# Moving the low half of the transposed probabilities from GpSimd to VectorE, with the queues around it reordered

## The chip, the cores and the metric

The kernel runs on one core of a Trainium2 chip. The metric is the device time of the whole program in microseconds, the median of several runs. The core has five engines with a queue of instructions each: TensorE (PE, matmuls), VectorE (DVE), ScalarE (ACT), GpSimd (POOL) and SyncE (SP), which here only issues DMAs. They meet through semaphores.

## What is computed

One perceiver block on 64 sequences of 32 tokens (512 numbers each), with a context of 257 rows for each sequence. It has three stages with residuals: cross attention with 16 heads of 64, an attention among the heads of one token, and a gated MLP. The change touches cross attention alone:

```python
x = x + xattn(layernorm(x), ctx)      # the stage the change touches
x = x + attn(layernorm(x))
x = x + ffn(layernorm(x))

# xattn, cut to what matters (x: 64 x 32 x 512, context: 64 x 257 x 512)
xn = layernorm(x) * gamma + beta
q = (xn @ w_q).reshape(B, 32, 16, 64)
k, v = split(context @ w_kv)           # each 16 heads of 64
scores = einsum('bqhd,bkhd->bhqk', q * 64 ** -0.5, k)
attn = softmax(scores)
out = einsum('bhqk,bkhd->bqhd', attn, v).reshape(B, 32, 1024)
out = (out @ w_out + b_out) * tanh(gate)
```

## The kernel before, in words

Queries are projected first. Cross attention then never forms keys or values for the whole context: it folds the key weights into the queries (`fold_pair`, L573), multiplies the folded queries by the context (`score_tile`, L593), mixes the context by the probabilities (`mix_chunk`, L611), and multiplies the mix by the value weights (`out_half`, L625). Each matmul operand is held as a high part (rounded) and a low part (the rest), and each product is three matmuls (L83 to L85).

One turn of the loop treats four sequences, called batches 0 to 3 (`GB = 4`); 16 turns do all 64, of which 15 stand in a hardware loop (turns 0 to 14) and the last one behind it. All 16 heads of a batch give 512 rows, in four tiles. A turn on TensorE is, in this order: scores of batch 1, mix of batch 0, scores of 2 and 3, mix of 1, three folds for the next turn, mix of 2, three folds, mix of 3, half of the output, two folds, scores of batch 0 of the next turn, the other half of the output.

Between the scores and the mix of a batch, a tile goes through this chain: `row_max` (DVE, L686), `exps` (ACT, L836), `invert` (DVE, the reciprocal of the sum, L691), `normalise` (POOL, L519), `turn_tiles` (DVE transposes, L695), `exchange` (four DMAs on SP into `prob_T`, L414), `high_probs` (ACT, two halves `pT_hi`, L846), `low_probs` (POOL, two halves `pT_lo` = `prob_T` - `pT_hi`, L528). The mix is four chunks of six matmuls; chunk c writes PSUM bank 6 or 7 in turn, and `keep_mix` (DVE, L713) copies it out, so chunk c waits for the copy of chunk c - 2. The first chunk waits for `pT_lo`.

The context comes in twice, as rows (`raw_n`) and transposed (`raw_T`). ACT rounds each (`high_n`, L830, `high_T`, L824) and POOL takes the difference (`low_n`, L514, `low_T`, L509), which also frees the raw buffer for the next load on SP. Each engine runs its list in the written order: `turn` of `sync` (L447), `gpsimd` (L534), `tensor` (L644), `vector` (L740), `scalar` (L873). In names such as `split(2, 0)` and `copy(1, 1)` below, the first number is the batch and the second the half, the tile or the chunk.

Of the kernel before, what the change touches and what calls it, by code (L numbers as in the profile page):

```python
# [323 lines left out]
def cross_attention(nc, ctx, ps, ident, hw, ahead, ctx_nat, ctx_T, last_T, q_dram, v_dram, o_hi, o_lo, identity, heads):  # L324
# [81 lines left out]
    def sync(sp, first_loads):  # L406
# [40 lines left out]
        def turn(t, more):  # L447
# [4 lines left out]
            exchange(t, 1)  # L452
            sp.wait_ge(nlo_done.sem, nlo_done.at(t, 2))
            load_n(t, 2)
            if more:
                sp.wait_ge(Tlo_done.sem, Tlo_done.at(t, 4))
                load_T(t, 4)
            else:
                load_w(range(PAIRS // 2 + 1))
            exchange(t, 2)  # L460
            sp.wait_ge(nlo_done.sem, nlo_done.at(t, 3))
            load_n(t, 3)
            if not more:
                load_w(range(PAIRS // 2 + 1, PAIRS + 2))
            exchange(t, 3)
            if more:
                sp.wait_ge(nlo_done.sem, nlo_done.at(t, 4))
                load_n(t, 4)
                for b in range(5, GB + 3):
                    sp.wait_ge(Tlo_done.sem, Tlo_done.at(t, b))  # L470
                    load_T(t, b)
# [36 lines left out]
    def gpsimd(pool, first_bias):  # L508
# [19 lines left out]
        def low_probs(t, b):  # L528
            for k in range(KT):
                pool.wait_ge(pT_hi.sem, pT_hi.at(t, b * KT + k + 1))  # L530
                pool.tensor_tensor(pT[b % 2][1][:, k, :], prob_T[:, k, :], f32(pT[b % 2][0][:, k, :]), ALU.subtract)\  # L531
                    .then_inc(pT_lo.sem, 1)

        def turn(t, more):  # L534
            low_probs(t, 0)
            normalise(t, 1)
            low_n(t, 1)
            low_T(t, 3)
            low_probs(t, 1)
            normalise(t, 2)  # L540
            low_n(t, 2)
            normalise(t, 3)
            low_probs(t, 2)
            low_n(t, 3)
            if more:
                low_T(t, 4)
            low_probs(t, 3)
            if more:
                low_T(t, 5)
                normalise(t, GB)  # L550
                low_n(t, GB)
                low_T(t, GB + 2)
            else:
                pool.wait_ge(scores_ready.sem, scores_ready.at(t, GB * TILES))
                w_low(pool, range(0, 16, 2))
                first_bias()
                w_low(pool, range(16, PIECES, 2))
# [127 lines left out]
    def vector(dve, first_bias):  # L685
# [9 lines left out]
        def turn_tiles(t, b, tiles):  # L695
            if b > 0:
                dve.wait_ge(pT_lo.sem, pT_lo.at(t, KT * b))
# [5 lines left out]
        def first_softmax(t, b):  # L703
# [7 lines left out]
            turn_tiles(t, b, (2, 3))  # L711

# [27 lines left out]
        def turn(t, more):  # L740
# [4 lines left out]
            invert(t, 1, 1)  # L745
            row_max(t, 1, 3)
            invert(t, 1, 2)
            invert(t, 1, 3)
            keep_mix(t, 0, 0)
            turn_tiles(t, 1, (0,))  # L750
            keep_mix(t, 0, 1)
            turn_tiles(t, 1, (1, 2, 3))
            keep_mix(t, 0, 2)
            keep_mix(t, 0, 3)
# [3 lines left out]
            invert(t, 2, 0)  # L758
            row_max(t, 2, 2)
# [16 lines left out]
            keep_mix(t, 1, 0)  # L776
            keep_mix(t, 1, 1)
            keep_mix(t, 1, 2)
            keep_mix(t, 1, 3)
            turn_tiles(t, 3, range(TILES))  # L780
# [4 lines left out]
            keep_mix(t, 2, 1)  # L785
            if more:
                low_fold(t, 1, 2)
            keep_mix(t, 2, 2)
            keep_mix(t, 2, 3)
# [3 lines left out]
            for c in range(DC):  # L793
                keep_mix(t, 3, c)
                if more and c == 1:
# [27 lines left out]
    def scalar(act, first_tanh):  # L823
# [49 lines left out]
        def turn(t, more):  # L873
            exps(t, 1, (0,))
            high_probs(t, 0)
            exps(t, 1, (1, 2, 3))
# [11 lines left out]
            if more:  # L888
                for j in range(3):
                    high_fold(t, 1, j)  # L890
            high_probs(t, 3)
            if more:
                for j in range(3, 6):
                    high_fold(t, 1, j)
                high_T(t, 5)
# [948 lines left out]
```

## Time and profile before

| | us |
|---|---|
| median of 3 runs | 1861.36 (1859.09 to 1863.79) |
| the profiled execution, device time | 1861.36 |
| its span, first to last instruction | 1859.6 |
| PE busy in the span | 1811.5 |
| one turn of the loop | 63.4 |

The span is 1.8 us shorter than the device time of the same execution. The loop of cross attention runs from about 153 to 1107 us of the span, its last turn to about 1160; the head attention and the MLP follow. The granted clock of TensorE is 1.00 (2.4 GHz) nearly everywhere; a few stretches stand at 0.50 (1.2 GHz). A timeline row has its start, its duration, the engine, the line and the operation; a duration that covers several instructions has their number behind it. The duration of a TensorE matmul is modelled, so what TensorE loses is read from the starts.

### The profile page before, as it was taken

What the parts mean: (1) busy time and instruction counts of PE and PEld (TensorE: products, weight loads), DVE (VectorE), ACT (ScalarE), POOL (GpSimd) and SP (SyncE); (2) the same over time, 40 slices, a digit from 0 to 9 for tenths busy, and PEclk for the clock granted to TensorE, in tenths of its full rate; (3) what the DMA queues carried; (4) which work ended last, traced back from release to release, by engine and by line L of the source; (5) the groups of instructions that cost most, each with busy time, mean ns of one, the idle gap of its engine ahead of it and who ended that gap; (6) DMA issues with size and microseconds to landing.
All of it is one profiled execution on the core that took longest, in us unless ns stands there. A gap on an engine that the chain in (4) does not pass through costs nothing.

```text
span 1859.6 us, 36507 instructions
## 1 busy us (share of the span) xinstructions
PE 1811.5 (97%) x13584; PEld 1554.0 (84%) x13584; DVE 1060.6 (57%) x2143; ACT 662.6 (36%) x1356; POOL 715.5 (38%) x674
## 2 busy tenths in 40 slices
PE   5988999999999999999999998999999999999999
PEld 4868888988998898889888987788887778888887
DVE  6614665566556655665665555788889743333322
ACT  3234445444545454454445444411111411111111
POOL 3015557555755665576557557421111000000000
PEclk9998999999999999999999999999999999999999
DMA  7324445444543544355445447533241411010100
GB/s 250 125 95 109 114 113 147 117 119 120 139 128 98 139 125 128 98 147 136 113 113 147 117 117 214 154 98 102 84 142 46 148 34 68 1 68 0 44 1 23
DMA packets 236118, 199.16 MB, mean 107 GB/s; under 512 B 12768, under 2 KB 193376, under 8 KB 236064
## 3 DMA queue, kind: packets, MB, share of 16 engines
q1 hardware_dynamic: 231632, 189.78, 35.7%
q10 hardware_dynamic: 4432, 8.65, 1.3%
q8 instruction: 36, 0.59, 0.1%
q14 instruction: 18, 0.15, 0.0%
HBM read 131.01 MB, written 33.82 MB: 89 GB/s over the span
## 4 chain that ended last, share of the span: by engine, by line
PE 56%; POOL 16%; issue 12%; DVE 5%; DMA 2%; SPq 1%; ACT 1%; POOLq 0%; ACTq 0%; DVEq 0%
PE s_ps L83 15%; PE s_ps L84 14%; PE s_ps L85 14%; POOL x_prob L522 5%; POOL x_pT_lo L531 5%; PE s_ps L581 4%; POOL w_cT_lo L511 4%; PE s_ps L633 3%; DVE w_space_lo L722 2%; POOL x_cn_lo L516 2%; PE s_ps L1357 1%; DVE x_blocks L700 1%; PE s_ps L1368 1%; PE s_ps L640 1%; DMA x_prob_T<-x_blocks 1%
## 5 line engine op out<-in xcount | busy, mean ns | idle before, releaser
L83 PE MATMUL s_ps<-w_cT_hi,w_space_hi 128*128 128x258 f32 x1024 | 293.8, 287 | 0.0
L84 PE MATMUL s_ps<-w_cT_lo,w_space_hi 128*128 128x258 f32 x1024 | 290.4, 284 | 0.0
L85 PE MATMUL s_ps<-w_cT_hi,w_space_lo 128*128 128x258 f32 x1024 | 288.8, 282 | 0.0
L522 POOL TENSOR_TENSOR x_prob<-x_prob,x_share 128x256 f32<-128x256 f32 x256 | 152.6, 616 | 224.8 <-DVE x_share L693 221.2
L715 DVE COPY x_mix<-s_ps 128x512 f32<-128x512 f32 x256 | 174.6, 686 | 95.4 <-PE s_ps L85 93.1
L83 PE MATMUL s_ps<-x_pT_hi,x_cn_hi 128*128 128x512 f32 x512 | 208.7, 408 | 12.3 <-POOL x_pT_lo L531 8.4
L531 POOL TENSOR_TENSOR x_pT_lo<-x_prob_T,x_pT_hi 128x512 fp32r<-128x512 f32 x128 | 163.4, 1298 | 131.6 <-ACT x_pT_hi L851 131.6
L843 ACT ACTIVATE x_prob<-s_ps,x_negmax 128x257 f32<-128x257 f32 x256 | 121.3, 474 | 245.7 <-DVE x_negmax L688 241.5
L85 PE MATMUL s_ps<-x_pT_hi,x_cn_lo 128*128 128x512 f32 x512 | 202.4, 395 | 0.0
L84 PE MATMUL s_ps<-x_pT_lo,x_cn_hi 128*128 128x512 f32 x512 | 201.8, 394 | 0.0
L83 PEld LDWEIGHTS s_ps<-w_cT_hi,w_space_hi 128*128 128x128 f32 x1024 | 193.9, 189 | 5.2 <-issue 2.8
L84 PEld LDWEIGHTS s_ps<-w_cT_lo,w_space_hi 128*128 128x128 f32 x1024 | 194.3, 190 | 0.7
L85 PEld LDWEIGHTS s_ps<-w_cT_hi,w_space_lo 128*128 128x128 f32 x1024 | 193.4, 189 | 0.0
L722 DVE TENSOR_TENSOR w_space_lo<-s_ps,w_space_hi 128x512 fp32r<-128x512 f32 x256 | 160.6, 678 | 47.2 <-DMA x_own<-identity 32.4
L688 DVE TENSOR_REDUCE x_negmax<-s_ps 128x1 f32<-128x257 f32 x256 | 107.4, 420 | 125.4 <-PE s_ps L85 125.4
L511 POOL TENSOR_TENSOR w_cT_lo<-e_raw_T,w_cT_hi 128x1028 fp32r<-128x1028 f32 x64 | 141.3, 2208 | 53.6 <-ACT w_cT_hi L828 53.6
L516 POOL TENSOR_TENSOR x_cn_lo<-e_raw_n,x_cn_hi 128x1024 fp32r<-128x1024 f32 x64 | 153.3, 2395 | 0.6 <-ACT x_cn_hi L834 0.4
L856 ACT ACTIVATE w_space_hi<-s_ps 128x512 fp32r<-128x512 f32 x256 | 130.4, 609 | 33.7 <-PE s_ps L581 33.7
L700 DVE STREAM_TRANSPOSE x_blocks<-x_prob 128x256 f32<-128x256 f32 x256 | 102.9, 426 | 67.9 <-POOL x_prob L522 51.5
L581 PEld LDWEIGHTS s_ps<-e_q,e_wk 64*128 64x128 f32 x2048 | 121.4, 193 | 22.3 <-issue 13.4
L633 PE MATMUL s_ps<-x_mix,e_wv 128*64 128x128 f32 x2048 | 138.3, 275 | 0.9 <-DVE x_mix L715 0.8
L581 PE MATMUL s_ps<-e_q,e_wk 64*128 64x128 f32 x2048 | 130.6, 282 | 7.5 <-SPq L491 4.9
(204 smaller groups left out, 3573.5 us busy)
## 6 DMA issues: line engine op xcount, KB each, us to landing
e_raw_T<-ctx_T SPq DMA_DIRECT2D x64, 514.0 KB, 4.7
e_raw_n<-ctx_nat SPq DMA_DIRECT2D x64, 512.0 KB, 4.1
x_prob_T<-x_blocks SPq DMA_DIRECT2D x256, 128.0 KB, 2.7
q<-q_q ACTq DMA_DIRECT2D x16, 512.0 KB, 2.8
e_q<-q SPq DMA_DIRECT2D x16, 512.0 KB, 4.2
o_hi<-x_o_hi SPq DMA_DIRECT2D x32, 256.0 KB, 3.0
o_lo<-x_o_lo SPq DMA_DIRECT2D x32, 256.0 KB, 3.8
a_oT_hi<-o_hi SPq DMA_DIRECT2D x16, 512.0 KB, 4.4
```

What stands on the lines that cost most here:

```text
L83: pe.matmul(out, lhs[0], rhs[0], start=start, stop=False)
L84: pe.matmul(out, lhs[0], rhs[1], start=False, stop=False)
L85: return pe.matmul(out, lhs[1], rhs[0], start=False, stop=stop)
L511: pool.tensor_tensor(cT[b % 2][1][:, :, 0:SK], raw_T[:, :, :], f32(cT[b % 2][0][:, :, 0:SK]), ALU.subtract).then_inc(Tlo_done.sem, 1)
L516: pool.tensor_tensor(cn[b % 2][1][:, :, :], raw_n[:, :, :], f32(cn[b % 2][0][:, :, :]), ALU.subtract).then_inc(nlo_done.sem, 1)
L522: pool.tensor_tensor(prob[:, i, 0:KT * P], prob[:, i, 0:KT * P], share[:, i:i + 1].to_broadcast([P, KT * P]), ALU.mult)\
L531: pool.tensor_tensor(pT[b % 2][1][:, k, :], prob_T[:, k, :], f32(pT[b % 2][0][:, k, :]), ALU.subtract)\
L581: mm = pe.matmul(ps[:, FOLD_BANK[j][h], c * P:(c + 1) * P], wk[r, j, c * P:(c + 1) * P], q[r, j, :], start=True, stop=True)
L633: pe.matmul(out[h], w_v[:, c, n * HE:(n + 1) * HE], mix[:, c, :, place(n)], start=c == 0, stop=False)
L715: dve.tensor_copy(mix[:, c, b, :], ps[:, M_BANK[c % 2], :]).then_inc(mix_kept.sem, 1)
L722: dve.tensor_tensor(lo, ps[:, FOLD_BANK[j][h], :].rearrange("p (c n) -> p c n", n=SQ), f32(hi), ALU.subtract).then_inc(fold_lo.sem, 1)
L856: act.activation(of_head(fold[0], 2 * j + h), ps[:, FOLD_BANK[j][h], :].rearrange("p (c n) -> p c n", n=SQ), ACT.Copy)\
```

## The change

`low_probs` is gone from POOL. DVE gets the same subtraction as `split_probs`, with the same operands, two instructions a batch. On DVE the two halves of batches 0 and 1 stand together between other work, those of batches 2 and 3 one by one between the copies of the mix. `turn_tiles` no longer waits for `pT_lo`, and the transposes, copies and low folds around it are in another order. On POOL `low_T(4)` goes ahead of `low_n(3)`. On ACT the second exponential of batch 1 goes ahead of `high_probs(0)`, and `high_T(5)` ahead of `high_probs(3)` and three folds. On SP `load_T(5)` goes ahead of `exchange(3)`, and the loads become a loop.

```diff
@@ -449,26 +449,16 @@
             if more:
                 sp.wait_ge(fold_ready.sem, fold_ready.at(t, PAIRS))
                 load_q(t, 1)
-            exchange(t, 1)
-            sp.wait_ge(nlo_done.sem, nlo_done.at(t, 2))
-            load_n(t, 2)
-            if more:
-                sp.wait_ge(Tlo_done.sem, Tlo_done.at(t, 4))
-                load_T(t, 4)
-            else:
-                load_w(range(PAIRS // 2 + 1))
-            exchange(t, 2)
-            sp.wait_ge(nlo_done.sem, nlo_done.at(t, 3))
-            load_n(t, 3)
-            if not more:
-                load_w(range(PAIRS // 2 + 1, PAIRS + 2))
-            exchange(t, 3)
-            if more:
-                sp.wait_ge(nlo_done.sem, nlo_done.at(t, 4))
-                load_n(t, 4)
-                for b in range(5, GB + 3):
-                    sp.wait_ge(Tlo_done.sem, Tlo_done.at(t, b))
-                    load_T(t, b)
+            for b in range(GB - 1):
+                exchange(t, b + 1)
+                if b + 2 < GB or more:
+                    sp.wait_ge(nlo_done.sem, nlo_done.at(t, b + 2))
+                    load_n(t, b + 2)
+                if more:
+                    sp.wait_ge(Tlo_done.sem, Tlo_done.at(t, b + 4))
+                    load_T(t, b + 4)
+                elif b < 2:
+                    load_w(range(b * (PAIRS + 2) // 2, (b + 1) * (PAIRS + 2) // 2))
             if not more:
                 load_w(range(PAIRS + 2, RING))
                 first_loads(0)
@@ -525,26 +515,16 @@
             pool.tensor_tensor(last_z[:, :, b % GB], prob[:, :, SK - 1], share[:, :], ALU.mult)\
                 .then_inc(last_ready.sem, 1)
 
-        def low_probs(t, b):
-            for k in range(KT):
-                pool.wait_ge(pT_hi.sem, pT_hi.at(t, b * KT + k + 1))
-                pool.tensor_tensor(pT[b % 2][1][:, k, :], prob_T[:, k, :], f32(pT[b % 2][0][:, k, :]), ALU.subtract)\
-                    .then_inc(pT_lo.sem, 1)
-
         def turn(t, more):
-            low_probs(t, 0)
             normalise(t, 1)
             low_n(t, 1)
             low_T(t, 3)
-            low_probs(t, 1)
             normalise(t, 2)
             low_n(t, 2)
             normalise(t, 3)
-            low_probs(t, 2)
+            if more:
+                low_T(t, 4)
             low_n(t, 3)
-            if more:
-                low_T(t, 4)
-            low_probs(t, 3)
             if more:
                 low_T(t, 5)
                 normalise(t, GB)
@@ -693,8 +673,6 @@
             dve.reciprocal(share[:, i:i + 1], total[:, i:i + 1]).then_inc(share_done.sem, 1)
 
         def turn_tiles(t, b, tiles):
-            if b > 0:
-                dve.wait_ge(pT_lo.sem, pT_lo.at(t, KT * b))
             for i in tiles:
                 dve.wait_ge(probs_ready.sem, probs_ready.at(t, b * TILES + i + 1))
                 dve.transpose(blocks[:, :, i, :], prob[:, i, 0:KT * P].rearrange("p (k n) -> p k n", n=SQ))\
@@ -710,6 +688,12 @@
             invert(t, b, TILES - 1)
             turn_tiles(t, b, (2, 3))
 
+        def split_probs(t, b, halves):
+            for k in halves:
+                dve.wait_ge(pT_hi.sem, pT_hi.at(t, b * KT + k + 1))
+                dve.tensor_tensor(pT[b % 2][1][:, k, :], prob_T[:, k, :], f32(pT[b % 2][0][:, k, :]), ALU.subtract)\
+                    .then_inc(pT_lo.sem, 1)
+
         def keep_mix(t, b, c):
             dve.wait_ge(mixed.sem, mixed.at(t, b * DC + c + 1))
             dve.tensor_copy(mix[:, c, b, :], ps[:, M_BANK[c % 2], :]).then_inc(mix_kept.sem, 1)
@@ -743,19 +727,20 @@
             invert(t, 1, 0)
             row_max(t, 1, 2)
             invert(t, 1, 1)
+            split_probs(t, 0, (0, 1))
             row_max(t, 1, 3)
             invert(t, 1, 2)
             invert(t, 1, 3)
+            turn_tiles(t, 1, (0, 1))
             keep_mix(t, 0, 0)
-            turn_tiles(t, 1, (0,))
-            keep_mix(t, 0, 1)
-            turn_tiles(t, 1, (1, 2, 3))
-            keep_mix(t, 0, 2)
-            keep_mix(t, 0, 3)
+            turn_tiles(t, 1, (2, 3))
+            for c in range(1, DC):
+                keep_mix(t, 0, c)
 
             row_max(t, 2, 0)
             row_max(t, 2, 1)
             invert(t, 2, 0)
+            split_probs(t, 1, (0, 1))
             row_max(t, 2, 2)
             invert(t, 2, 1)
             turn_tiles(t, 2, (0,))
@@ -774,25 +759,31 @@
             invert(t, 3, 3)
 
             keep_mix(t, 1, 0)
+            split_probs(t, 2, (0,))
             keep_mix(t, 1, 1)
+            split_probs(t, 2, (1,))
+            turn_tiles(t, 3, (0,))
             keep_mix(t, 1, 2)
+            turn_tiles(t, 3, (1,))
             keep_mix(t, 1, 3)
-            turn_tiles(t, 3, range(TILES))
+            turn_tiles(t, 3, (2, 3))
             if more:
                 low_fold(t, 1, 0)
                 low_fold(t, 1, 1)
             keep_mix(t, 2, 0)
+            if more:
+                low_fold(t, 1, 2)
             keep_mix(t, 2, 1)
-            if more:
-                low_fold(t, 1, 2)
+            split_probs(t, 3, (0,))
             keep_mix(t, 2, 2)
+            split_probs(t, 3, (1,))
             keep_mix(t, 2, 3)
             keep_last(t)
             if more:
                 low_fold(t, 1, 3)
             for c in range(DC):
                 keep_mix(t, 3, c)
-                if more and c == 1:
+                if more and c == 0:
                     low_fold(t, 1, 4)
                 elif not more:
                     w_low(dve, range(2 * c + 1, 2 * c + 3, 2))
@@ -871,9 +862,9 @@
                 .then_inc(o_hi_done.sem, 1)
 
         def turn(t, more):
-            exps(t, 1, (0,))
+            exps(t, 1, (0, 1))
             high_probs(t, 0)
-            exps(t, 1, (1, 2, 3))
+            exps(t, 1, (2, 3))
             high_n(t, 1)
             high_T(t, 3)
             exps(t, 2, (0, 1))
@@ -888,11 +879,11 @@
             if more:
                 for j in range(3):
                     high_fold(t, 1, j)
+                high_T(t, 5)
             high_probs(t, 3)
             if more:
                 for j in range(3, 6):
                     high_fold(t, 1, j)
-                high_T(t, 5)
             else:
                 w_high(range(RING))
             high_out(t, 0)
```

VectorE in the loop, around the copies of the mix of batch 1 (`x_mix`); `x_pT0_lo` is the split of batch 2, `x_blocks` the transposes of batch 3. Before:

```order
L693 RECIPROCAL x_share<-x_total 128x1 x2
L715 COPY x_mix<-s_ps 128x512 x4
L697 REGISTER_ALU
L700 STREAM_TRANSPOSE x_blocks<-x_prob 128x8x32 x4
L720 REGISTER_ALU
```

After:

```order
L673 RECIPROCAL x_share<-x_total 128x1 x2
L699 COPY x_mix<-s_ps 128x512
L693 REGISTER_ALU
L694 TENSOR_TENSOR x_pT0_lo<-x_prob_T,x_pT0_hi 128x512
L699 COPY x_mix<-s_ps 128x512
L693 REGISTER_ALU
L694 TENSOR_TENSOR x_pT0_lo<-x_prob_T,x_pT0_hi 128x512
L678 STREAM_TRANSPOSE x_blocks<-x_prob 128x8x32
L699 COPY x_mix<-s_ps 128x512
```

The four copies stood together; now the first half of the split stands between the first and the second, the other half and a transpose behind the second.

GpSimd at the same place of the loop, behind the difference of the rows of batch 2 (`x_cn0_lo`); `x_prob` is `normalise` of batch 3, `w_cT0_lo` is `low_T(4)`, `x_cn1_lo` is `low_n(3)`. Before:

```order
L525 TENSOR_TENSOR x_last_z<-x_prob,x_share 128x4
L530 REGISTER_ALU
L531 TENSOR_TENSOR x_pT0_lo<-x_prob_T,x_pT0_hi 128x512
L530 REGISTER_ALU
L531 TENSOR_TENSOR x_pT0_lo<-x_prob_T,x_pT0_hi 128x512
L516 TENSOR_TENSOR x_cn1_lo<-e_raw_n,x_cn1_hi 128x1024
L510 REGISTER_ALU
L511 TENSOR_TENSOR w_cT0_lo<-e_raw_T,w_cT0_hi 128x4x257
```

After:

```order
L515 TENSOR_TENSOR x_last_z<-x_prob,x_share 128x4
L500 REGISTER_ALU
L501 TENSOR_TENSOR w_cT0_lo<-e_raw_T,w_cT0_hi 128x4x257
L506 TENSOR_TENSOR x_cn1_lo<-e_raw_n,x_cn1_hi 128x1024
L500 REGISTER_ALU
L501 TENSOR_TENSOR w_cT1_lo<-e_raw_T,w_cT1_hi 128x4x257
```

The low half of the probabilities stood right behind `normalise`; now `low_T(4)` stands there, with `low_n(3)` and `low_T(5)` behind it.

VectorE in the loop, ahead of the first copy of the mix of batch 0. Before:

```order
L688 TENSOR_REDUCE x_negmax<-s_ps 128x1
L693 RECIPROCAL x_share<-x_total 128x1 x2
L714 REGISTER_ALU
L715 COPY x_mix<-s_ps 128x512
L697 ISA
```

After:

```order
L694 TENSOR_TENSOR x_pT0_lo<-x_prob_T,x_pT0_hi 128x512
L693 REGISTER_ALU
L694 TENSOR_TENSOR x_pT0_lo<-x_prob_T,x_pT0_hi 128x512
L667 REGISTER_ALU
L668 TENSOR_REDUCE x_negmax<-s_ps 128x1
L673 RECIPROCAL x_share<-x_total 128x1 x2
L678 STREAM_TRANSPOSE x_blocks<-x_prob 128x8x32 x2
L698 REGISTER_ALU
L699 COPY x_mix<-s_ps 128x512
```

Two splits now stand ahead of the last maximum of batch 1, and two transposes between its reciprocals and the copy.

## Rows read from the trace of the kernel before

**Rows 1.** The page: busy time of each engine in the whole span.
```profile
PE 1811.5 (97%) x13584; PEld 1554.0 (84%) x13584; DVE 1060.6 (57%) x2143; ACT 662.6 (36%) x1356; POOL 715.5 (38%) x674
```

**Rows 2.** Waits of PE, 120 to 1110 us: total, times, longest.
```profile
...
PE s_ps L83 <- DVE x_mix L715: 3.8, 14, 0.7
PE s_ps L83 <- POOL x_pT_lo L531: 3.7, 1, 3.7
...
```

**Rows 3.** Windows: width, busy of PE, PEld, DVE, ACT, POOL, PEclk, DMA share, GB/s.
```profile
1148.30:1151.70 3.40, 3.22 (x8) 2.44 (x8) 1.29 (x2) 3.40 (x8) 3.40 (x4) 0.50 0.93 285
...
600.80:664.20 63.40, 63.09 (x578) 56.86 (x576) 37.38 (x84) 30.18 (x66) 38.39 (x37) 1.00 0.46 124
```

**Rows 4.** Timeline of PE, mix of batch 2, third chunk.
```profile
634.59 0.40 PE L84 MATMUL s_ps<-x_pT_lo,x_cn_hi 128*128 128x512 f32 x1
634.82 0.39 PE L85 MATMUL s_ps<-x_pT_hi,x_cn_lo 128*128 128x512 f32 x1
635.51 0.50 PE L83 MATMUL s_ps<-x_pT_hi,x_cn_hi 128*128 128x512 f32 x1 [0.31 <-DVE x_mix L715]
635.85 0.40 PE L84 MATMUL s_ps<-x_pT_lo,x_cn_hi 128*128 128x512 f32 x1
```

**Rows 5.** Groups by form: the subtraction on POOL; one on DVE while POOL idles.
```profile
L531 POOL TENSOR_TENSOR x_pT_lo<-x_prob_T,x_pT_hi 128x512 fp32r<-128x512 f32 x128 | 163.4, 1298 | 131.6 <-ACT x_pT_hi L851 131.6
...
L1688 DVE TENSOR_TENSOR f_h_lo<-f_h,f_h_hi 128x512 fp32r<-128x512 f32 x48 | 33.2, 693 | 34.4 <-ACT f_h_hi L1507 34.4
```

**Rows 6.** Timeline of DVE and of POOL, weight splits in the last turn.
```profile
1153.08 1.56 DVE L395 TENSOR_TENSOR w_cT_lo<-e_wk,w_cT_hi 128x512 fp32r<-128x512 f32 x1
...
1151.09 3.00 POOL L395 TENSOR_TENSOR w_space_lo<-e_wk,w_space_hi 128x512 fp32r<-128x512 f32 x2
1154.06 1.73 POOL L395 TENSOR_TENSOR w_space_lo<-e_q,w_space_hi 128x512 fp32r<-128x512 f32 x1
```

**Rows 7.** Timeline of DVE and of POOL in the loop, beside `keep_last`.
```profile
639.62 1.52 DVE L730 TENSOR_TENSOR x_last_p<-x_last_t,x_own 128x512 f32<-128x512 f32 x1
...
638.05 2.54 POOL L531 TENSOR_TENSOR x_pT_lo<-x_prob_T,x_pT_hi 128x512 fp32r<-128x512 f32 x2 [2.50 <-ACT x_pT_hi L851]
```

**Rows 8.** Timeline of DVE, POOL, ACT, SP and PE, mix of batch 1.
```profile
625.00 0.16 DVE L693 RECIPROCAL x_share<-x_total 128x1 f32<-128x1 f32 x1 [0.47 <-ACT x_prob L843]
...
626.65 0.69 DVE L715 COPY x_mix<-s_ps 128x512 f32<-128x512 f32 x1 [0.68 <-PE s_ps L85]
...
624.93 2.34 POOL L522 TENSOR_TENSOR x_prob<-x_prob,x_share 128x256 f32<-128x256 f32 x4
...
633.32 2.23 POOL L511 TENSOR_TENSOR w_cT_lo<-e_raw_T,w_cT_hi 128x1028 fp32r<-128x1028 f32 x1
...
624.87 1.05 ACT L828 ACTIVATE w_cT_hi<-e_raw_T 128x1028 fp32r<-128x1028 f32 x1
627.77 1.15 ACT L851 ACTIVATE x_pT_hi<-x_prob_T 128x512 fp32r<-128x512 f32 x2 [1.85 <-DMA x_prob_T<-x_blocks]
...
622.93 2.61 SPq L417 DMA_DIRECT2D x_prob_T<-x_blocks  x4
...
627.83 0.40 PE L83 MATMUL s_ps<-x_pT_hi,x_cn_hi 128*128 128x512 f32 x1
```

**Rows 9.** Timeline of DVE and PE, mix of batch 0.
```profile
606.86 0.43 DVE L688 TENSOR_REDUCE x_negmax<-s_ps 128x1 f32<-128x257 f32 x1 [0.95 <-PE s_ps L85]
...
608.25 0.69 DVE L715 COPY x_mix<-s_ps 128x512 f32<-128x512 f32 x1
...
610.23 1.09 DVE L700 STREAM_TRANSPOSE x_blocks<-x_prob 128x256 f32<-128x256 f32 x3
...
609.42 0.39 PE L83 MATMUL s_ps<-x_pT_hi,x_cn_hi 128*128 128x512 f32 x1
```

**Rows 10.** Timeline of PE, last turn: mix of batch 2 and of batch 3.
```profile
1143.80 0.40 PE L85 MATMUL s_ps<-x_pT_hi,x_cn_lo 128*128 128x512 f32 x1
1147.54 0.48 PE L83 MATMUL s_ps<-x_pT_hi,x_cn_hi 128*128 128x512 f32 x1 [3.34 <-POOL x_pT_lo L531]
```

More of the change, by code:

```diff
@@ L542, in turn @@
             normalise(t, 3)
-            low_probs(t, 2)
-            low_n(t, 3)
             if more:
                 low_T(t, 4)
-            low_probs(t, 3)
+            low_n(t, 3)
             if more:
@@ L784, in turn @@
             keep_mix(t, 2, 0)
-            keep_mix(t, 2, 1)
             if more:
                 low_fold(t, 1, 2)
+            keep_mix(t, 2, 1)
+            split_probs(t, 3, (0,))
             keep_mix(t, 2, 2)
+            split_probs(t, 3, (1,))
             keep_mix(t, 2, 3)
```

## The prediction, made before the changed kernel was run

> **What bounds the kernel now.** I read the page first: PE is busy 1811.5 of 1859.6 us [rows 1]. Then the windows, one turn wide: 63.09 of 63.40 us, at clock 1.00 [rows 3]. Then PE's waits inside the loop. There are two: 3.8 us for `copy` of the mix, in 14 of the 15 loop turns, and 3.7 us once for `pT_lo`, at the start of the loop [rows 2]. So POOL, which the change relieves, is hardly waited for in the loop; and DVE, which gets the work, is what PE does wait for.
>
> The wait for the copy is small but costs more than the wait row says, as the ends of matmuls are modelled. By starts: 634.82 to 635.51 is 0.69 where the pitch of these matmuls is 0.23 (634.59 to 634.82), so 0.46 lost, and the first matmul behind a stall takes 0.34 to the next start, 0.11 more than the pitch [rows 4]. I count 0.55 a turn, and 0.1 for the restart behind every stall below. In the last turn PE waits from about 1144.0 to 1147.54 for `pT_lo` of batch 3 [rows 10].
>
> Nothing else can be won in the loop: a turn has 0.55 us of stall for 62.85 us of matmuls. A loss has no such limit.
>
> **The parts with one answer.** POOL loses 8 x 1.30 = 10.4 us of work a turn [rows 5]; it is no bound, so this alone gives nothing. DVE gets 8 x 0.69 us [rows 5] on 37.4 of 63.4 busy [rows 3], which makes 43: no bound by its sum. What counts is where its list is blocked. `high_T(5)` and `load_T(5)` earlier feed a buffer that is needed only by the scores of the next turn, some 20 us later; `load_T(5)` waits for `low_T(4)`, done several us before the transposes of batch 3, so on SP it holds `exchange(3)` not at all. I put these at 0 each; if one were late, the transfer of 2.6 us of issuing [rows 8] would be hidden in the three folds.
>
> **The price of a split on DVE.** On an idle POOL, such an instruction (two inputs in SBUF) takes 0.69 us [rows 5]. Beside a POOL subtraction it does not: DVE begins at 1153.08 and ends at 1154.64, while POOL's pair runs from 1151.09 to 1154.09: it ends 0.55 behind POOL's, as if it had waited for all of it. POOL's next, from 1154.06, takes 1.73 where 1.30 is usual: it waited in turn [rows 6, 5]. In the loop it is the same: DVE's `keep_last` product from 639.62 ends at 641.14, 0.55 behind POOL's pair, which ends at 640.59 [rows 7]. So I price a split at 0.69 alone, and at (rest of POOL's instruction) + 0.55 otherwise. POOL's instructions in the loop are 0.6 us (`normalise`, 2.34 for four) and 2.2 us (`low_T`) [rows 8]. No row shows this DVE form beside a 2.2 us instruction: the bounds are 0.69 and 2.2 + 0.55; the rows at hand are all of the held kind, so I take that.
>
> The Trainium skill (SBUF — State Buffer, Who interferes with whom) says that a VectorE instruction with two SBUF inputs and a GpSimd one that reads SBUF share a read interface, and that the first to start keeps it to its end. The two cases of rows 6 and 7 agree for 1.3 us; by that rule the 2.2 us one holds it all too. If the interface were shared in small pieces, the sum would be the second rival below.
>
> **Mix of batch 1, the large term.** All in the times of the turn at 600.8, with PE shifted 0.6 by the mix of batch 0 (next part).
> - `high_T(4)` on ACT begins at 624.87 and takes 1.05 [rows 8]; shifted, it ends at 626.5. `normalise` of batch 3 ends about there too: its last reciprocal is at 625.00 [rows 8], shifted 625.6, then 0.6 and 0.2. So POOL runs `low_T(4)` from about 626.6 to 628.8.
> - `pT_hi` of batch 2 begins at 627.77 today, 2.2 behind the last of the four exchange DMAs issued from 622.93 to 625.54 [rows 8]. POOL no longer does `low_probs(1)` ahead of `normalise` of batch 2, but the splits of batch 1 now delay DVE's maxima of batch 2, so only some 0.7 us of that are won: `pT_hi` from 627.1, its first half done at 627.7. It can't come ahead of `low_T(4)`, as ACT does `high_T(4)` first.
> - DVE takes `copy(1, 0)`, then meets split(2, 0): ready at 627.7, POOL holds until 628.8, DVE free at 629.3. `copy(1, 1)`, at 626.65 today [rows 8], starts only then: 629.3 + 0.69 = 629.95, and PE 0.1 later.
> - The fourth chunk starts at 627.83 today [rows 8], shifted 628.45. It is released at 630.0: a stall of 1.55, and 0.1.
> Without the hold the copy ends at 628.3 + 0.69 = 629.0, a stall of 0.6.
>
> **Mix of batch 0.** The last maximum of batch 1 is at 606.86 today, the copy at 608.25 [rows 9]. Two splits come ahead of the maximum; their `pT_hi` is later by the exponential that goes ahead of it, and the second split meets a `normalise` (0.6), so the maximum starts at about 607.4, 0.55 late. Then two transposes stand ahead of the copy, 0.33 each (1.09 for three) [rows 9]: 0.65. The copy starts at 609.45, ends at 610.15. The third chunk starts at 609.42 today [rows 9], and at 609.6 if the second half of the split, done at 607.5, delays the first chunk a little. Stall 0.55 in all, and 0.1.
>
> **Mixes of batches 2 and 3.** The stall of today goes: `copy(2, 0)` now stands ahead of less work, as the transposes of batch 3 no longer wait for POOL. The splits of batch 3 meet `low_T(5)`, but the three folds (2.9 us) stand behind that mix and hide it. Gain 0.55.
>
> Per loop turn: 0.65 + 1.65 - 0.55 = 1.75 us; 15 turns: 26.3 us. At the first, `pT_lo` comes 0.6 us sooner, by 0.69 for 1.30. In the last, exchange and split of batch 3 come about 1.4 us sooner, less 0.65 for batch 0: -0.7. Sum: 26.3 - 0.6 - 0.7 = 25. The profiled execution took 1861.36 us, which is the median of the runs too; 1861.4 + 25 = 1886.
>
> **Rivals.**
> - The stalls grow. PE's clock stood at 0.50 for 3.4 us (1148.30 to 1151.70) just behind the stall of 3.5 us in the last turn [rows 3, 10], and not behind the small ones in the loop. If each 1.65 us stall did that, a turn would lose another 1.7 us, 15 turns 26: 1912. Against it: a stall of 1.65 is nearer to those that left the clock at 1.00. Chance 0.08.
> - No hold by the 2.2 us instruction: stalls 0.6 and 0.55 and two restarts, less 0.55, so 0.3 to 0.8 a turn at most; with the smaller ones hidden, nothing. 1861 to 1867, I say 1862. For it: no row shows the case. Against: rows 6 and 7. Chance 0.14.
> - Faster: the split misses `low_T(4)`. If POOL came to it over 0.9 us later than I have it, DVE would take the interface first and POOL would wait; batch 0's stall would vanish if its `pT_hi` stayed early. Then 15 x 0.55 = 8 and the last turn's 1.5 are gained: 1852. It decides at 0.9 us of POOL's delay in front of `low_T(4)`; but POOL has less to do than before, so it should be early. Chance 0.08.
> - The forecast, 1876 to 1897: 0.62. The remaining 0.08 lies between the second rival and it (a hold of part of the 2.2 us), about 1868 to 1876.
>
> **How the numbers follow.** The likeliest is 1886. Its own range is 1876 to 1897 (each large term off by a third). The range for 8 in 10 reaches down to 1865, into the case without the hold, and up to 1899; left out are the faster rival, half of the one without a hold and most of the clock's. Within 0.3% is 1855.8 to 1867, about what a measurement of this kernel can tell from no change. Faster by more: the third rival, 0.08. Within: the second, 0.13. Slower: 0.79.
>
> **What would show it.** PE waits in the loop for `x_mix` at about 1.5 us in every turn, the releaser a copy behind an `x_pT_lo` of DVE that lasts near 1.9 us while POOL is in `w_cT_lo`; a second wait of about 0.4 us in the mix of batch 0; a turn of 65.1 us. The forecast is wrong if those splits take 0.7 us beside `w_cT_lo`, if the turn stays within 0.3 us of 63.4, or if the clock row shows 0.50 inside the loop.

## The result, and the profile after

The changed kernel takes 1888.99 us (median of 4 runs, 1887.51 to 1890.64); the kernel before, run beside it, 1860.22 (4 runs, 1858.86 to 1863.79). The ratio is 1.0152, 95% interval 1.0134 to 1.017: slower by 1.5%. The forecast was 1886, with a range of 1865 to 1899. The profiled execution took 1887.96 us at a span of 1886.1, 26.5 us more than before. The medians are 28.8 us apart: the profiled execution of the kernel before (1861.36) was 1.1 above its median here, that of the changed kernel 1.0 below its own.

The page of the changed kernel, busy time of each engine, answers to [rows 1]:

```profile
PE 1821.3 (97%) x13584; PEld 1547.7 (82%) x13584; DVE 1150.8 (61%) x2271; ACT 664.8 (35%) x1356; POOL 565.2 (30%) x546
```

POOL has 150 us less and DVE 90 us more. PE has the same 13584 matmuls and its "busy" grows by only 10 us; so the loss is idle time. PE's waits between 120 and 1140 us, which answer to [rows 2] (total, times, longest):

```profile
PE s_ps L83 <- DVE x_mix L699: 20.4, 15, 1.4
...
PE s_ps L83 <- DVE x_pT_lo L694: 3.1, 1, 3.1
```

The wait for a mix copy has grown from 3.8 to 20.4 us: about 1.36 in each of 15 turns. This is the stall of one mix alone; those of mix 0, shown below, are so short that the row doesn't count them. The window of one turn, the same stretch as the one of [rows 3] (width, busy of PE, PEld, DVE, ACT, POOL, clock, DMA share, GB/s):

```profile
612.50:677.96 65.46, 63.96 (x578) 56.61 (x577) 43.07 (x92) 30.36 (x66) 28.93 (x29) 1.00 0.44 121
```

A turn takes 65.46 us where it took 63.40, at the same clock of 1.00, with DVE at 43.07 of 65.46. The 14 turns behind the first lie between 65.45 and 65.50. All of the following is read from the starts of matmuls: how long each mix takes from its first matmul to the first of what follows, median of the loop turns, in us. Turns are good to 0.02. Between these two kernels, the other parts of a turn differ by 0.02 at most. The last column goes from mix 0 of the last turn to the end of its output's matmuls.

| kernel | mix 0 | mix 1 | mix 2 | mix 3 | turn | last turn |
|---|---|---|---|---|---|---|
| before | 5.51 | 5.61 | 6.23 | 5.71 | 63.40 | 51.2 |
| changed | 6.23 | 7.26 | 5.81 | 5.82 | 65.46 | 49.5 |

So a turn changes by +0.72, +1.65, -0.42 and +0.11, which makes 2.06.

**The wait in mix 1.** The timelines of DVE, POOL and PE in the changed kernel (start, duration; in brackets the idle time before it and what ended it). PE's first matmul of mix 0 starts at 618.34 here where it started at 606.66 before, so 11.7 is to be added to the times that the prediction uses for this turn:

```profile
637.72 0.69 DVE L699 COPY x_mix<-s_ps 128x512 f32<-128x512 f32 x1 [0.17 <-PE s_ps L85]
639.03 2.11 DVE L694 TENSOR_TENSOR x_pT_lo<-x_prob_T,x_pT_hi 128x512 fp32r<-128x512 f32 x1 [0.62 <-ACT x_pT_hi L842]
641.06 0.68 DVE L699 COPY x_mix<-s_ps 128x512 f32<-128x512 f32 x1
641.66 0.68 DVE L694 TENSOR_TENSOR x_pT_lo<-x_prob_T,x_pT_hi 128x512 fp32r<-128x512 f32 x1
...
638.39 2.20 POOL L501 TENSOR_TENSOR w_cT_lo<-e_raw_T,w_cT_hi 128x1028 fp32r<-128x1028 f32 x1
...
640.04 0.40 PE L85 MATMUL s_ps<-x_pT_hi,x_cn_lo 128*128 128x512 f32 x1
641.79 0.50 PE L83 MATMUL s_ps<-x_pT_hi,x_cn_hi 128*128 128x512 f32 x1 [1.36 <-DVE x_mix L699]
```

The first split takes 2.11 us, the second 0.68. The first starts while `low_T(4)` is running on POOL (638.39 to 640.59) and ends at 641.14, 0.55 behind it. The copy behind it ends at 641.74, and PE starts its fourth chunk at 641.79, 1.75 us behind the matmul ahead, where the pitch (from start to start without a stall) is 0.23. Followed back from the matmul, the chain of waits says the same in one word (start, duration, what):

```profile
639.03 0.12 DVE x_pT_lo L694
639.15 1.91 issue
641.06 0.69 DVE x_mix L699
641.75 0.04 issue
641.79 0.50 PE s_ps L83
```

"issue" is time for which the profile shows no reason: the split's inputs were there and no wait is shown. What held it the chain can't tell; the row of POOL beside it shows what ran meanwhile, and the experiments show that it was the cause.

**The waits in mix 0.** DVE, POOL and PE, the same turn:

```profile
617.50 1.69 DVE L694 TENSOR_TENSOR x_pT_lo<-x_prob_T,x_pT_hi 128x512 fp32r<-128x512 f32 x2
619.11 0.41 DVE L668 TENSOR_REDUCE x_negmax<-s_ps 128x1 f32<-128x257 f32 x1
...
620.31 0.75 DVE L678 STREAM_TRANSPOSE x_blocks<-x_prob 128x256 f32<-128x256 f32 x2
620.99 0.66 DVE L699 COPY x_mix<-s_ps 128x512 f32<-128x512 f32 x1
...
617.66 0.98 POOL L512 TENSOR_TENSOR x_prob<-x_prob,x_share 128x256 f32<-128x256 f32 x1 [0.84 <-DVE x_share L673]
...
618.80 0.39 PE L85 MATMUL s_ps<-x_pT_hi,x_cn_lo 128*128 128x512 f32 x1
619.24 0.51 PE L83 MATMUL s_ps<-x_pT_hi,x_cn_hi 128*128 128x512 f32 x1
...
621.20 0.40 PE L85 MATMUL s_ps<-x_pT_hi,x_cn_lo 128*128 128x512 f32 x1
621.70 0.50 PE L83 MATMUL s_ps<-x_pT_hi,x_cn_hi 128*128 128x512 f32 x1
```

The pair of splits takes 1.69 and ends at 619.19, again 0.55 behind POOL's `normalise`, which in its turn took 0.98 where 0.61 is usual. PE waits for the pair's second half until 619.24 (0.21 lost), and until 621.70 (0.27 lost) for the copy that stands behind two transposes; each costs some 0.11 more for the restart.

### The profile page after: what moved, and what is told of

Same layout as the page of the kernel before. It is cut to its first block, busy times and chain, and to the rows that moved or that the text cites. A ratio compares the mean times of both kernels' runs of the same rounds, so it can differ in the third digit from the quotient of the medians.

```text
span 1886.1 us, 36306 instructions
## 1 busy us (share of the span) xinstructions
PE 1821.3 (97%) x13584; PEld 1547.7 (82%) x13584; DVE 1150.8 (61%) x2271; ACT 664.8 (35%) x1356; POOL 565.2 (30%) x546
## 4 chain that ended last, share of the span: by engine, by line
PE 68%; issue 7%; DVE 6%; POOL 5%; DMA 3%; SPq 2%; ACT 2%; ACTq 0%; POOLq 0%; DVEq 0%
PE s_ps L83 19%; PE s_ps L84 17%; PE s_ps L85 17%; PE s_ps L561 7%; PE s_ps L613 3%; DMA x_prob_T<-x_blocks 3%; POOL x_prob L512 2%; SPq L417 2%; DVE x_negmax L668 2%; POOL w_cT_lo L501 2%; DVE x_blocks L678 2%; DVE x_mix L699 1%; ACT x_pT_hi L842 1%; PE s_ps L1348 1%; PE s_ps L1359 1%
## 5 line engine op out<-in xcount | busy, mean ns | idle before, releaser
L512 POOL TENSOR_TENSOR x_prob<-x_prob,x_share 128x256 f32<-128x256 f32 x256 | 162.0, 636 | 488.0 <-DVE x_share L673 479.4
L83 PE MATMUL s_ps<-x_pT_hi,x_cn_hi 128*128 128x512 f32 x512 | 214.3, 419 | 28.6 <-DVE x_mix L699 23.3
L83 PEld LDWEIGHTS s_ps<-x_pT_hi,x_cn_hi 128*128 128x128 f32 x512 | 97.0, 189 | 77.5 <-DVE x_mix L699 43.2
L847 ACT ACTIVATE w_space_hi<-s_ps 128x512 fp32r<-128x512 f32 x256 | 130.7, 612 | 51.2 <-PE s_ps L561 51.2
L694 DVE TENSOR_TENSOR x_pT_lo<-x_prob_T,x_pT_hi 128x512 fp32r<-128x512 f32 x128 | 118.5, 946 | 34.4 <-ACT x_pT_hi L842 34.3
```

Source lines behind the costliest of these rows:

```text
L83: pe.matmul(out, lhs[0], rhs[0], start=start, stop=False)
L512: pool.tensor_tensor(prob[:, i, 0:KT * P], prob[:, i, 0:KT * P], share[:, i:i + 1].to_broadcast([P, KT * P]), ALU.mult)\
L847: act.activation(of_head(fold[0], 2 * j + h), ps[:, FOLD_BANK[j][h], :].rearrange("p (c n) -> p c n", n=SQ), ACT.Copy)\
```

## The experiments

The first four ran together: the kernel before beside them took 1861.65 us (12 runs). Each has its edit, what was expected, and what came.

**One input in place of two.** The changed kernel; the two splits of batch 2 become an operation of equal length with one input:

```diff
+        def one_input(t, b, halves):
...
+                dve.transpose(spare[:, k, :], prob_T[:, k, 0:480]).then_inc(pT_lo.sem, 1)
...
-            split_probs(t, 2, (0,))
+            one_input(t, 2, (0,))
...
-            split_probs(t, 2, (1,))
+            one_input(t, 2, (1,))
```

The kernel leaves out the low half of batch 2: its matmuls read that of batch 0, which stands in the same buffer.

> The changed kernel, with the two DVE subtractions of batch 2 replaced by DVE transposes of the same prob_T (480 of 512 columns) into a spare tile, in the same place and behind the same wait, so with one input in SBUF in place of two; the low part of batch 2 keeps the values of batch 0. Theory (DVE's two-input instruction is held by GpSimd's low_T): the transpose takes 0.65 to 0.7 us beside low_T, the stall in the mix of batch 1 falls from 1.5 to 0.2 to 0.6 us, the turn from 65.47 to about 64.0, the time from 1889 to about 1867. Rival (the copy is late because the exchange of batch 2 lands late, whatever GpSimd does): the stall stays at 1.5 and the time at 1889.

Measured: 1867.34 us (1865.68 to 1868.61), ratio 1.0033 [1.002, 1.0045]; mix 1 takes 5.82, the turn 64.01. DVE and POOL:

```profile
629.94 0.68 DVE L701 STREAM_TRANSPOSE x_spare<-x_prob_T 128x480 f32<-128x480 f32 x1 [0.67 <-ACT x_pT_hi L848]
630.55 0.65 DVE L705 COPY x_mix<-s_ps 128x512 f32<-128x512 f32 x1
...
629.25 2.22 POOL L502 TENSOR_TENSOR w_cT_lo<-e_raw_T,w_cT_hi 128x1028 fp32r<-128x1028 f32 x1
...
638.03 1.28 DVE L712 TENSOR_TENSOR w_space_lo<-s_ps,w_space_hi 128x512 fp32r<-128x512 f32 x2
639.22 0.68 DVE L705 COPY x_mix<-s_ps 128x512 f32<-128x512 f32 x1
639.86 1.02 DVE L695 TENSOR_TENSOR x_pT_lo<-x_prob_T,x_pT_hi 128x512 fp32r<-128x512 f32 x1
...
638.12 2.21 POOL L502 TENSOR_TENSOR w_cT_lo<-e_raw_T,w_cT_hi 128x1028 fp32r<-128x1028 f32 x1 [1.60 <-ACT w_cT_hi L825]
```

At the same place, beside the same instruction of POOL, one input takes 0.68 where two took 2.11. Below, beside the next `low_T` (638.12 to 640.33), all three kinds stand in a row: two folds with one input in PSUM and one in SBUF take 1.28 for the pair, a copy from PSUM 0.68, both unhindered; the split of batch 3, with two in SBUF, takes 1.02 and ends 0.55 behind POOL's. The list of DVE takes as long as in the changed kernel, so its length was not what cost the 1.4.

**The old order of the parts of T.** The changed kernel with `low_T(4)` behind `low_n(3)` again, `high_T(5)` and the loads where they stood before (the part on POOL is shown):

```diff
-            if more:
-                low_T(t, 4)
             low_n(t, 3)
             if more:
+                low_T(t, 4)
```

> The changed kernel with low_T(4) behind low_n(3) on GpSimd again, and the loads of T on SP and high_T(5) on ACT as before; the splits stay on DVE. GpSimd then idles while DVE does the first split of batch 2. Theory (the hold): that split takes 0.69 us, the turn about 64.1, the time about 1868. Rival (late exchange, or too much work on DVE): the turn stays at 65.4, the time at 1889.

Measured: 1867.33 us (1864.59 to 1869.79), ratio 1.0032 [1.0019, 1.0044]; mix 1 5.85, turn 64.04. Now POOL idles beside the splits:

```profile
630.55 0.69 DVE L703 TENSOR_TENSOR x_pT_lo<-x_prob_T,x_pT_hi 128x512 fp32r<-128x512 f32 x1 [0.66 <-ACT x_pT_hi L851]
631.16 0.68 DVE L708 COPY x_mix<-s_ps 128x512 f32<-128x512 f32 x1
631.76 0.68 DVE L703 TENSOR_TENSOR x_pT_lo<-x_prob_T,x_pT_hi 128x512 fp32r<-128x512 f32 x1
...
629.69 0.20 POOL L525 TENSOR_TENSOR x_last_z<-x_prob,x_share 128x4 f32<-128x4 f32 x1
634.78 2.39 POOL L516 TENSOR_TENSOR x_cn_lo<-e_raw_n,x_cn_hi 128x1024 fp32r<-128x1024 f32 x1 [4.89 <-ACT x_cn_hi L834]
```

The subtraction itself, unchanged, takes 0.69. Take away either partner of the collision, and the same 1.4 us a turn is gone. Of the 1.65 of mix 1 some 0.2 stay in both versions (5.82 and 5.85 for 5.61): the copy is still behind the split, and 0.1 late. Behind the copy, in the next experiment, they go too.

**The split behind the copy.** The changed kernel with one line of DVE's list moved, so that both halves stand behind the copy:

```diff
-            split_probs(t, 2, (0,))
             keep_mix(t, 1, 1)
+            split_probs(t, 2, (0,))
```

> The changed kernel with both splits of batch 2 behind the second copy of the mix of batch 1 instead of around it; one line moves. The hold stays, but nobody waits behind it. Theory (the wait is of the copy queued behind the held split): the stall of 1.5 goes, the turn falls to about 64.2, the time to about 1870. Rival (DVE has too much to do in this stretch): the loss moves to the next copy or the next mix and the time stays over 1880.

Measured: 1867.93 us (1866.52 to 1869.38), ratio 1.0037 [1.0023, 1.0052]; mix 1 5.61, mix 2 6.08, turn 64.07:

```profile
630.25 0.69 DVE L699 COPY x_mix<-s_ps 128x512 f32<-128x512 f32 x1 [0.68 <-PE s_ps L85]
630.86 2.06 DVE L694 TENSOR_TENSOR x_pT_lo<-x_prob_T,x_pT_hi 128x512 fp32r<-128x512 f32 x2
...
629.54 2.23 POOL L501 TENSOR_TENSOR w_cT_lo<-e_raw_T,w_cT_hi 128x1028 fp32r<-128x1028 f32 x1
```

The split is still held (2.06 for the pair), and mix 1 is as fast as before: PE never waited for the split, only for the copy queued behind it. Mix 2 gives 0.27 back: its fourth chunk now waits for `copy(2, 1)`, which stands behind three folds on DVE and ends at 640.21 (the matmuls start at 639.80 and 640.26, 0.46 apart).

**The copy of mix 0 ahead of the transposes.** The changed kernel with the first copy ahead of two transposes, and the second ahead of the other two:

```diff
-            turn_tiles(t, 1, (0, 1))
             keep_mix(t, 0, 0)
+            turn_tiles(t, 1, (0, 1))
+            keep_mix(t, 0, 1)
             turn_tiles(t, 1, (2, 3))
-            for c in range(1, DC):
+            for c in range(2, DC):
```

> The changed kernel with the first copy of the mix of batch 0 ahead of the two transposes of batch 1 instead of behind them. The forecast priced the two transposes at 0.65 us of lateness of that copy. Theory: the mix of batch 0 takes 6.23 - 0.5 = 5.7 us, the turn falls by 0.4 to 0.5, the time to about 1882. Rival (the mix of batch 0 is late by the second split alone): less than 0.15 a turn, 1887 to 1889.

Measured: 1882.52 us (1880.27 to 1884.17), ratio 1.0114 [1.0097, 1.0131]; mix 0 5.84, turn 65.03. So 0.39 of the 0.72 us of mix 0 go with the order of copies and transposes. Where the other 0.33 are, PE's timeline shows:

```profile
618.52 0.39 PE L85 MATMUL s_ps<-x_pT_hi,x_cn_lo 128*128 128x512 f32 x1
618.96 0.51 PE L83 MATMUL s_ps<-x_pT_hi,x_cn_hi 128*128 128x512 f32 x1
619.30 0.40 PE L84 MATMUL s_ps<-x_pT_lo,x_cn_hi 128*128 128x512 f32 x1
```

The fourth matmul comes 0.44 behind the third and the fifth 0.34 behind it, and no other of this mix is late: PE waits for the second half of the split itself (0.21, and 0.11 for the restart). The pair ends at 618.90, held as before by a `normalise`. The maximum behind the splits is as late as ever, but costs nothing by itself once the copy is ahead of the transposes.

The second four ran together too, beside them the kernel before at 1861.85 us (14 runs).

**The order of T without the moved splits.** The kernel before with the changed order on POOL, ACT and SP (the part on POOL is shown, the other two are as in the change); the low halves stay on POOL:

```diff
             low_probs(t, 2)
-            low_n(t, 3)
             if more:
                 low_T(t, 4)
+            low_n(t, 3)
             low_probs(t, 3)
```

> The kernel before, with only the order of the transposed inputs' parts as in the changed kernel: low_T(4) ahead of low_n(3) on GpSimd, high_T(5) ahead of the exponentials' scaling of batch 3 on ScalarE, and the changed order of loads on SyncE; the low halves of the probabilities stay on GpSimd, the list of VectorE is that of before. The prediction put this reorder at 0 in the changed kernel, where GpSimd has the room; e1_one_input and e2_old_T agree within 0.03 us a turn, which bears that out there. Theory A: it costs nothing because GpSimd no longer holds the low halves; with them still on GpSimd, the 2.2 us of low_T(4) stand ahead of or between them, so the low half of batch 2 comes later, and TensorE waits for it: up to 0.9 us a turn, 1870 to 1876. Theory B: the order is free in itself (the buffer is needed only by the scores of the next turn): 1860 to 1863.

Measured: 1869.98 us (1869.15 to 1873.0), ratio 1.0049 [1.0036, 1.0063], turn 64.11: at the low end of theory A, but in another place. Mix 1 and mix 2 are as before (5.61, 6.22); it is mix 3 that takes 6.28 for 5.71, and another 0.16 pass ahead of its first matmul. SP and POOL:

```profile
638.77 0.38 SPq L408 DMA_DIRECT2D e_raw_T<-ctx_T  x1
639.26 2.92 SPq L417 DMA_DIRECT2D x_prob_T<-x_blocks  x4
...
636.41 2.20 POOL L501 TENSOR_TENSOR w_cT_lo<-e_raw_T,w_cT_hi 128x1028 fp32r<-128x1028 f32 x1
...
645.22 2.91 POOL L521 TENSOR_TENSOR x_pT_lo<-x_prob_T,x_pT_hi 128x512 fp32r<-128x512 f32 x2 [4.25 <-ACT x_pT_hi L841]
```

SP waits to issue `load_T(5)` until `low_T(4)` is done (638.61, behind the splits of batch 2), and `exchange(3)` is queued behind it, from 639.26, though DVE's transposes begin at 636.48 and end at 637.90. So `pT_hi` and the low half of batch 3 come too late. This is read from the rows; no run moves that load alone. The low half of batch 2 doesn't, as it still stands ahead of `low_T(4)`: that part of what was expected was wrong.

**One copy ahead of a fold.** The kernel before, with nothing of the change; `copy(2, 0)` and the second fold change places. `copy(2, 1)` stood ahead of the third fold already, so of the two moves that the text below names only the first is one:

```diff
                 low_fold(t, 1, 0)
-                low_fold(t, 1, 1)
             keep_mix(t, 2, 0)
+            if more:
+                low_fold(t, 1, 1)
             keep_mix(t, 2, 1)
             if more:
                 low_fold(t, 1, 2)
```

> The kernel before, with copy(2, 0) of VectorE ahead of the second of the folds that stand before it, and copy(2, 1) ahead of the third; nothing else. The kernel before waits 0.55 us in each loop turn at the third chunk of the mix of batch 2, for a copy that stands behind two folds (its mix of batch 2 takes 6.23 us from start to start where an undisturbed one takes 5.7). Theory A: the wait goes and nothing takes its place, as the folds are needed only by the next turn: mix of batch 2 at 5.7, 15 x 0.5 = 8 us less, 1853 to 1855. Theory B: the folds, now later, delay the copies of the mix of batch 3 or the output behind them, so that the time only moves within the turn: 1859 to 1863.

Measured: 1854.54 us (1854.35 to 1856.31), ratio 0.9965 [0.9951, 0.9978]: faster than both kernels. Mix 2 takes 5.82, mix 3 5.70, the turn 62.97. PE's waits between 120 and 1140 us:

```profile
...
PE s_ps L83 <- POOL x_pT_lo L531: 3.8, 2, 3.6
...
PE s_ps L83 <- DVE x_mix L715: 0.8, 1, 0.8
```

In this stretch one wait for a copy is left, of 0.8 us, in the last turn. The 14 waits in the loop, 3.8 us in [rows 2], are gone. Mix 2 is 0.41 shorter for it, where the row makes 0.27 a turn and the prediction counted 0.55.

**The changed kernel mended.** The splits stay on DVE; its list is put right in four places (two of them are the edits shown for the split behind the copy and for the copy of mix 0; the other two are these):

```diff
                 low_fold(t, 1, 0)
-                low_fold(t, 1, 1)
             keep_mix(t, 2, 0)
             if more:
-                low_fold(t, 1, 2)
+                low_fold(t, 1, 1)
             keep_mix(t, 2, 1)
+            if more:
+                low_fold(t, 1, 2)
...
-                if more and c == 0:
+                if more and c == 1:
```

> The changed kernel with VectorE's list mended in four places: both halves of the split of batch 2 behind the second copy of the mix of batch 1; the first copy of the mix of batch 0 ahead of the transposes and the second between them; copy(2, 0) and copy(2, 1) ahead of the second and third fold; low_fold(4) back behind the second copy of the mix of batch 3. The split stays on VectorE. Theory A (each stall is one copy queued behind something): mixes at 5.84, 5.61, 5.75 and 5.71 us, of which the first keeps 0.33 us over the kernel before, for the two splits ahead of the last maximum; turn 63.2, last turn 1.9 us less than before: 1856 to 1858. Theory B (the split on VectorE costs by itself, by holding the read interface against GpSimd or delaying the next maxima): some of the 0.1 to 0.5 us a mix stays wherever it is put, 1864 to 1868.

Measured: 1857.27 us (10 runs, 1856.04 to 1858.16), ratio 0.9975 [0.9966, 0.9984]; mixes 5.83, 5.61, 5.81, 5.72, turn 63.29. Mixes 1 and 3 are back at the values of before, and with the gain in mix 2 the kernel beats the one before, all with the work still on DVE. So of the changed kernel's loss nearly all was the order of the list. What the move itself costs stays: 0.32 a turn in mix 0, the wait for the second half of the split, 4.8 us in 15 turns. The last turn gives back 1.0 of that (50.2 for 51.2; 1.9 was expected), and the kernel is 2.7 us behind the version with one copy moved.

**The splits on DVE in the last turn alone.** The loop of the version with one copy ahead of a fold, and

```diff
-        turn(TURNS - 1, False)
+        last_turn(TURNS - 1, False)
```

where `last_turn` is DVE's list of the last turn with the splits in it, and POOL leaves its low halves out there. It isn't quite the list of the changed kernel: the first two copies of mix 0 and the second of mix 1 stand ahead of the transposes and of the splits, as in the mended one.

> The loop of the kernel before with the order of folds and copies of f2_copy_first, and in the last turn alone the splits on VectorE, as in the changed kernel (there the last turn took 45.5 us where it took 47.4 before). Theory A: both gains add, 8 in the loop and 1.5 to 2 in the last turn: 1851 to 1853. Theory B: the last turn's gain came from the changed loop before it and not from its own splits: the same as f2_copy_first, 1853 to 1855.

Measured: 1854.32 us (1852.75 to 1855.69), ratio 0.9959 [0.9945, 0.9972]: in theory B's range. It can't be told from the version without these splits (1854.54; the intervals overlap). In the trace the mixes 1 to 3 of the last turn are 0.8 us shorter (23.06 for 23.89), but the turn ahead is 0.6 longer (63.54 for 62.97; why stays open), and the loop began 0.8 later; what gain there is, is too small for these runs to show.

## Why the prediction was right in its size, and where it missed

- **Mix of batch 1, +1.65: held.** Forecast and trace, the forecast shifted by 11.7: `low_T(4)` on POOL 638.3 to 640.5, measured 638.39 to 640.59; the split's end 641.0, measured 641.14; PE released at 641.7, measured 641.79; stall 1.55, measured 1.52 (1.75 less the pitch). That the hold makes it was argued ahead from 1.3 us neighbours. That it holds for one of 2.2 us the trace now shows, and the two experiments that take away either partner, and the one that moves the copy, show that it is the cause. The split was ready 0.4 us sooner than forecast (639.03 for 639.4), which changed nothing, as POOL set its end; so it lasted 2.11, where the prediction's own times make 1.6 and its list of signs 1.9. The stall without the hold was priced at 0.6, and came to 0.1 (0.35 and 0.38 from start to start for a pitch of 0.23).
- **Mix of batch 0, +0.65: +0.72, near in part by luck.** The maximum came at 619.11 (forecast 619.1), the copy at 620.99 (621.15). From the chunk's start today, 609.42, to the forecast end of the copy, 610.15, are 0.73 us, and 0.83 with the restart; I had counted from 609.6 and so left out the 0.2 by which the split's second half delays the first chunk. That this copy came 0.16 sooner than forecast hid the slip. The stall is in two pieces (0.21 and 0.27) with two restarts, where I had counted one. The experiment with the copy moved gives 0.39 to the piece of the copy and 0.33 to that of the split.
- **Mix of batch 2, -0.55: -0.42.** The stall went; the mix still takes 5.81, not the 5.7 of an undisturbed one behind a fold.
- **Mix of batch 3, 0: +0.11. This step was missing.** The diff moves `low_fold(4)` from behind the second to behind the first copy of that mix. Put back, in the mended version, mix 3 is at 5.72; two of the other three mends, tried alone above, left it at 5.82 and 5.81. What the third does to it, the folds around the copies of mix 2, wasn't tried apart.
- **The earlier `high_T(5)` and `load_T(5)`, 0: held, on the condition the prediction names**, that `low_T(4)` is done several us before the transposes of batch 3. The order of T alone, with POOL still busy with the low halves, breaks this condition and costs 8 us. So a late exchange isn't hidden in the three folds, as I had it: it came through to mix 3.
- **The first `pT_lo`, -0.6: held.** The stall ahead of the first mix of all went from 4.01 to 3.40 us, from start to start.
- **The first turn counted in full, 1.75: +1.05. This step failed.** It went from 66.44 to 67.49 where the others grew by 2.06. In the kernel before, its mix 0 already took 8.08 and its mix 2 6.65; they went to 8.27 and 5.81. How much of that is the change can't be said: in the three experiments that leave mix 0 as it is in the changed kernel, the first one took 6.94 to 8.29.
- **Last turn, -0.7: -1.7. The step that failed is the 0.65 for batch 0 there.** In the kernel before, that mix already took 6.08 in the last turn, as PE waited there for POOL's split:

```profile
1115.15 0.50 PE L83 MATMUL s_ps<-x_pT_hi,x_cn_hi 128*128 128x512 f32 x1 [0.21 <-POOL x_pT_lo L531]
```

  A wait was already in the place where I put one; the mix went from 6.08 to 6.15 only. (The mixes behind it took 21.98 for 23.70; I had 1.4 for these 1.7.) I had carried a term of the loop into the last turn without looking at its own rows. The kernels with the splits on DVE in the last turn have 21.73 to 23.06 for its mixes 1 to 3, the three with them on POOL 23.28 to 23.89: the gain is there in each, but its size goes from 0.2 to 2.2, and the two with the mended list have the least of it (22.96 and 23.06).
- **The sum.** A turn of 65.1 was forecast, 65.46 came. 14 turns of 2.06 and the first of 1.05 make 29.9, the last turn -1.7, and mix 0 of the first turn begins 1.9 us sooner (158.1 for 160.0). Of these 1.9, 0.6 are the first `pT_lo`, and 1.3 passed before it and are chance: with the same code up to there, the experiments on the changed kernel begin at 159.2 to 161.0. Sum 26.3, and 26.5 in the two profiled executions. My 25 is so near since the loop was 0.3 a turn too cheap, 4.6 us in 15 turns, while the first and the last turn were each 1 us too dear and chance took 1.3. Against the medians, 28.8 apart, it is 3.8 short.
- **The rivals.** No hold (1862): out, 2.11 for 0.69. Faster, the split missing `low_T(4)` (1852): out, POOL began 0.64 us before DVE. The clock (1912): out in the loop, which has 1.00 from 165 us to its end though PE stood for 1.75 us in every turn. Behind the longer stall of the last turn it did fall, as before:

```profile
165.00:1173.00 1008.00, 983.89 (x8791) 870.22 (x8789) 660.45 (x1417) 464.87 (x1014) 444.44 (x433) 1.00 0.45 122
1174.20:1177.60 3.40, 3.26 (x7) 2.18 (x8) 3.36 (x5) 3.40 (x8) 3.40 (x3) 0.50 1.09 342
...
1171.23 0.39 PE L85 MATMUL s_ps<-x_pT_hi,x_cn_lo 128*128 128x512 f32 x1
1174.31 0.77 PE L83 MATMUL s_ps<-x_pT_hi,x_cn_hi 128*128 128x512 f32 x1 [2.70 <-DVE x_mix L699]
```

  (Windows as in [rows 3], and PE's timeline.) There PE had started nothing for 3.08 us, and its clock was at 0.50, which is 1.2 GHz, for 3.4 us.

The Trainium skill (SBUF — State Buffer, Who interferes with whom) states the rule that the large term follows: whichever engine begins first keeps the shared read interface to the end of its instruction. Every timeline above agrees: two inputs in SBUF beside POOL's 2.2 us took 2.11 and ended 0.55 behind it, while one input took 0.68, and one in SBUF with one in PSUM 0.64 (1.28 for two).

## What to carry to other kernels

Work moved from an engine that is hardly waited for to one with room by its busy share still costs what waits behind it: list what stands next in the queue, and ask who waits for that. In these traces VectorE and GpSimd, when both read SBUF with two inputs, take turns by whole instructions, so place the short one where the other idles, and the instruction that releases TensorE ahead of it. And before work is moved at all, look for the one wait the profile names: here one copy put ahead of a fold gave 7 us, more than the best kernel tried with the loop's splits on DVE.

## What the runs showed of the hardware

- A held DVE subtraction of 128x512 ends 0.55 us behind POOL's instruction, whether that took 0.98 us (619.19 behind 618.64), 1.3 (641.14 behind 640.59 in [rows 7]) or 2.2 (641.14 behind 640.59 in the changed kernel, 640.88 behind 640.33 in the one with one input). In the changed kernel 46 of the 128 splits began while such an instruction ran, and every one ended 0.55 behind it; the 67 with none beside them took 0.67 to 0.69. So the price of a hold is the rest of POOL's instruction and 0.55, to the hundredth.
- The hold goes both ways within one pair: POOL's `normalise` came while the first split ran, took 0.98 for 0.61, and then kept DVE's second split waiting.
- The clock did not fall for a stall of 1.75 us in every turn, fifteen times over, nor for one of 2.30 (first turn of the kernel with the copy of mix 0 moved, clock 1.00 from 165 to 1169 us). It fell to 0.50 behind one of 3.08. In a later stage PE starts nothing for 2.96 us in both these kernels: in the changed one the clock is at 0.50 right behind it (1457.50 to 1460.90), in the other at 1.00 (1452.30 to 1455.70). So the length of a stall alone doesn't tell whether the clock falls.
- A gap of 0.35 us from start to start, 0.12 above the pitch, already costs the 0.11 of a restart on top: in the kernel with one input, mix 1 takes 5.82 for 5.61.
